# Cross-attention prologue in four groups of two tiles, with work moved between engines

**Profile.** How to read it: one execution, slowest core, us unless ns; L and a number is a source line. 1 busy time by engine, 2 the same in 40 slices (tenths; PEclk the granted TensorE clock), 3 DMA queues, 4 the chain that set the end, 5 groups by cost and what they waited for, 6 DMA issues and landing times.

```text
span 311.7 us, 5483 instructions; the slowest of 8 cores (308.9 to 311.7 us)
## 1 busy us (share of the span) xinstructions
PE 264.9 (85%) x1904; PEld 224.3 (72%) x1904; DVE 206.1 (66%) x624; ACT 151.1 (48%) x360; POOL 164.0 (53%) x155
## 2 busy tenths in 40 slices
PE   0695779595979999979987999979999979997996
PEld 0464675374867777767986999867777767986996
DVE  1357694786667776788487755666768688487361
ACT  1465711343757484837642352576665646811220
POOL 1135750359086868672054358377878773045350
PEclk9999579687999999999997999999999999996999
DMA  6999500000000000005020000340000000000101
GB/s 158 206 300 316 199 11 0 0 1 3 0 0 2 9 2 11 1 12 202 11 71 4 3 0 2 116 155 0 12 1 10 0 8 2 11 9 2 34 1 50
DMA packets 9634, 15.08 MB, mean 48 GB/s; under 512 B 1326, under 2 KB 8123, under 8 KB 9608
## 3 DMA queue, kind: packets, MB, share of 16 engines
q1 hardware_dynamic: 9464, 14.62, 15.6%
q0 software_dynamic: 144, 0.13, 0.3%
HBM read 13.56 MB, written 0.66 MB: 46 GB/s over the span
## 4 chain that ended last, share of the span: by engine, by line
PE 32%; DVE 23%; POOL 21%; issue 14%; ACT 4%; DMA 4%; SPq 1%; POOLq 0%; DVEq 0%; ACTq 0%
PE ps L1056 11%; POOL rn L477 9%; POOL w_lo L508 4%; DMA xq<-x_seq 4%; POOL w_hi L505 3%; PE ps L1066 3%; DVE probs L1379 3%; PE ps L983 3%; PE ps L930 2%; DVE rot L1332 2%; PE ps L1001 2%; DVE rot L1337 2%; PE ps L913 2%; DVE ssum L1317 2%; PE ps L876 1%
## 5 line engine op out<-in xcount | busy, mean ns | idle before, releaser
L477 POOL TENSOR_TENSOR rn<-ssum,minus_half 128x8 f32<-128x8 f32 x21 | 35.7, 1698 | 26.9 <-DVE ssum L1321 26.7
L913 PE MATMUL ps<-attn_hi_sb,xT 128*128 128x512 f32 x128 | 47.5, 421 | 1.5 <-DVE onorm L1402 1.5
L1379 DVE CUSTOM_DVE_ANT_0 probs<-ps,mask_sb,rn 128x256 f32<-128x256 f32 x80 | 33.7, 479 | 19.9 <-PE ps L956 19.9
L546 POOL TENSOR_TENSOR hidl<-hid,hidh 114x256 fp32r<-114x256 f32 (+3 forms) x24 | 21.2, 884 | 47.3 <-DVE hidh L1477 47.3
L695 ACT ACTIVATE probs<-probs,minus_max 128x256 f32<-128x256 f32 x80 | 39.6, 497 | 12.0 <-DVE minus_max L1379 11.7
L913 PEld LDWEIGHTS ps<-attn_hi_sb,xT 128*128 128x128 f32 x128 | 24.8, 194 | 11.0 <-DVE onorm L1402 4.1
L1056 PE MATMUL ps<-hnTh,w_hi 128*114 128x256 f32 (+3 forms) x96 | 31.2, 325 | 1.1 <-DVE hnTl L1464 1.1
L1056 PE MATMUL ps<-hnTh,w_lo 128*114 128x256 f32 (+3 forms) x96 | 29.9, 311 | 0.0
L1056 PE MATMUL ps<-hnTl,w_hi 128*114 128x256 f32 (+3 forms) x96 | 29.8, 310 | 0.0
L743 ACT ACTIVATE gel<-ps,cols 114x256 f32<-114x256 f32 (+3 forms) x24 | 12.7, 528 | 34.2 <-PE ps L1056 29.5
L930 PE MATMUL ps<-ident,rot 128*128 128x128 f32 x168 | 22.0, 286 | 7.3 <-ACT sq L673 6.1
(11 more groups left out here) (160 smaller groups left out, 679.7 us busy)
## 6 DMA issues: line engine op xcount, KB each, us to landing
attn_w<-wqkv SPq DMA_DIRECT2D x2, 1536.0 KB, 14.0
w_flat<-w SPq DMA_DIRECT2D x2, 1364.0 KB
w_in<-w SPq DMA_DIRECT2D x2, 570.0 KB
xq<-x_seq SPq DMA_DIRECT2D x2, 512.0 KB, 8.8
attn_w<-wo SPq DMA_DIRECT2D x2, 512.0 KB, 9.6
rows<-rows SPq DMA_DIRECT2D x1, 769.0 KB
xw<-xw SPq DMA_DIRECT2D x1, 768.0 KB, 8.5
state<-x_own SPq DMA_DIRECT2D x1, 768.0 KB, 16.3
```

Source lines behind the costliest of these rows:

```text
L477: pool.tensor_tensor(rn[:, t % 2, c], ssum[:, c], minus_half[:, 0:H], ALU.pow).then_inc(inverted, 1)
L546: pool.tensor_tensor(hidl[0:MW[m], m, 0:width], hid[0:MW[m], m, 0:width], f32(hidh[0:MW[m], m, 0:width]), ALU.subtract).then_inc(hid_lo, 1)
L913: mm = pe.matmul(bank[:, :], xT[:, a, c, at:at + P], wqkv_s[b][:, c, i * INNER:(i + 1) * INNER], start=(c == n == 0), stop=(c == DC - 1 an ...
L1379: dve.tensor_tensor_reduce(out=probs[:, a, i, :], in0=score_of(a, i), in1=mask, scale=rn[:, t % 2, H + h:H + h + 1], scalar=-MASKED, op0=A ...
```

**Starting point.**

| | before |
|---|---|
| timed, median of 2 | 319.98 us (318.1 to 321.86) |
| the profiled execution | 314.21 us |
| span of its slowest core | 311.7 us (308.9 to 311.7) |
| PE busy | 264.9 us, 85% |
| DVE busy | 206.1 us, 66% |
| POOL busy | 164.0 us, 53% |
| ACT busy | 151.1 us, 48% |

**Computes.**

```python
xn = layernorm(x, eps=1e-5)                                  # no gain, no shift
qh = split_heads(layernorm(xn  @ wq, gamma, beta, eps=1e-6)) # 16 heads of 16
kh = split_heads(layernorm(ctx @ wk, gamma, beta))
vh = split_heads(layernorm(ctx @ wv, gamma, beta))
q = relu(qh) + 1e-6;  k = (relu(kh) + 1e-6) * mask;  v = vh * mask
kv = einsum('bhnd,bhne->bhde', k, v)
z = 1 / (einsum('bhnd,bhd->bhn', q, k.sum(-2)) + 1e-6)
att = einsum('bhnd,bhde,bhn->bhne', q, kv, z).reshape(b, -1, 256)  # no transpose back
x = x + tanh(g0) * layernorm(att @ dense_w + dense_b, gamma, beta)
x = x + tanh(g1) * ffn_block(layernorm(x, eps=1e-5))         # two layers
```

**Modification.**

- x comes in four pieces of two tiles, with tokens already in the order that the attention's output wants: in partition (i, a) of tile m lies token 16a + 8i + m. The weights wq come ahead of wk and wv; own rows of x come after wqkv.
- x is no longer normalised. It is transposed as it is, and its mean is taken out of the weights: PE forms the column means of wq, DVE subtracts them (`wq_c`). The variance of x enters the second norm as its epsilon.
- The context's norm, features and products stand between the groups. Features go straight to `qTs`; groups attend and divide one by one, for all 16 heads.
- The dense layer's bias is put into PSUM by a matmul with the identity, ahead of att. Two tiles share one bank.
- The pairs of tiles go through both norms one by one; the third pair does so within the first attention step. The halo's factor is put on two small tiles of POOL instead of on the tile by ACT.
- POOL scales the rotary tables in parts (DVE did), adds beta pair by pair, and splits the weights one by one. DVE rotates the keys of tiles 0 and 1 (POOL rotated those of tile 1). The split of wo moves to t = 2, in both layers. Sums of squares have two buffers.

```diff
-XG = QT // 2
+XG = 2
+NXG = QT // XG
@@ load
+            load_x(0)
+            sp.dma_start(ident[:, :], ident_in).then_inc(d_ident, 16)
+            sp.dma_start(xw[:, :, 0:D], xw_in[:, :, 0:D]).then_inc(d_xw, 16)
+            sp.dma_start(ctx_sb[:, :], ctx_in).then_inc(d_ctx, 16)
+            load_x(1)
+            sp.dma_start(xw[:, :, D:3 * D], xw_in[:, :, D:3 * D]).then_inc(d_xkv, 16)
+            sp.dma_start(kv_rows[:, :, :], kv_rows_in.partition_broadcast(CTX)).then_inc(d_kv_rows, 16)
+            sp.dma_start(cols[:, :], cols_in).then_inc(d_cols, 16)
+            load_x(2)
+            load_x(3)
@@ POOL
+            def scale_tables(l, tiles, done):
+                pool.wait_ge((d_tab, d_tab1)[l], 16)
+                pool.wait_ge(folded, 1)
+                for i in range(2):
+                    part = tab[:, l, tiles, i, :, :]
+                    scale = row("qk_scale", HD, (l * 2 + i) * HD).unsqueeze(1).unsqueeze(1)
+                    ins = pool.tensor_tensor(part, part, scale.to_broadcast((P, tiles.stop - tiles.start, 2, HD)), ALU.mult)
+                ins.then_inc(done, 1)
-            split_attn(0, (2, 1, 0))
+            split_attn(0, (1,))
+            add_beta((0, 1))
+            split_attn(0, (0,))
+            scale_tables(0, slice(0, 2), tab_ready)
+            split_attn(0, (2,))
+            inverse_std("lno", 0, rs_done["lno"])
...
+                    if t == 1:
+                        if l == 0:
+                            scale_tables(0, slice(2, T), tab_ready)
+                            inverse_std("lno", 2, rs_done["lno"])
+                    if t == 2:
                         split_attn(l, (3,))
+                    if t == T - 1 and l + 1 < LAYERS:
+                        scale_tables(l + 1, slice(0, T), tab1_ready)
@@ ACT
             x_in(0)
+            copy_ctxT()
             x_in(1)
+            q_in(0)
+            x_in(2)
+            q_in(1)
+            q_out(0)
+            x_in(3)
+            q_in(2)
+            q_out(1)
...
+            round_attn(0, 0, 2)
+            q_in(3)
+            q_out(2)
+            q_out(3)
+            round_attn(0, 2, 3)
             round_output(0)
@@ PE
+            def mean_of_weights():
+                pe.wait_ge(d_xw, 16)
+                pe.wait_ge(means_set, 1)
+                for c in range(DC):
+                    mm = pe.matmul(ps[7][:, 0:D], mean_w[:, :], xw[:, c, 0:D], start=(c == 0), stop=(c == DC - 1))
+                mm.then_inc(weights_mean, 1)
+            def set_dense_b(k):
+                pe.wait_ge(d_rows, 16)
+                for t in range(k * YG, (k + 1) * YG):
+                    pe.matmul(y_bank(t), ident[:, :], row("dense_b", D), start=(t % YG == 0), stop=False)
-                    pe.wait_ge(ones_set, 1)
-                    mm = pe.matmul(y_bank(t), ones[0:1, :], row("dense_b", D, parts=1), start=False, stop=True)
@@ DVE
+            def centre_weights():
+                dve.wait_ge(weights_mean, 1)
+                dve.tensor_tensor(wq_c[:, :, :], xw[:, :, 0:D], ps[7][:, 0:D].unsqueeze(1).to_broadcast((P, DC, D)),
+                                  ALU.subtract).then_inc(wq_centred, 1)
             y_stats(0)
             centre(0)
+            residual(0)
             y_stats(1)
-            residual(0)
             centre(1)
-            y_stats(2)
...
@@ DVE, step(l, t)
                 row_max(l, t, 1)
+                if l == 0 and t == 1:
+                    y_stats(2)
+                    centre(2)
...
+                if l == 0 and t == 1:
+                    residual(2)
                 normalise_keys(l, t + 1)
```

More of the change, by code:

```diff
@@ L215, in program @@
         xq = sb("xq", [P, QT, D], over="kL")
[L216 to L219, removed]
+        xT_all = sb("xT_all", [P, DC, S], over="probs")
+        qn = sb("qn", [P, 2 * XG, D], over="onorm")
         qTs = sb("qTs", [P, DC, QT, P], over="values")
-        att = sb("att", [P, XHN, QT, XD], over="pT")
+        att = sb("att", [P, XH, QT, XD], over="pT")
         attT = sb("attT", [P, DC, XHN, ROWS_OF_HEAD], over="kH")
@@ L240, in program @@
             "d_ctx d_xw d_rows d_cols d_own d_dense d_blocks d_small d_attn_w d_output_w d_tab d_ffn_w d_out")
-        d_xq = sems("d_xq0 d_xq1")
+        d_xq = [sem(f"d_xq{k}") for k in range(NXG)]
+        d_xkv = sem("d_xkv")
+        d_kv_rows = sem("d_kv_rows")
+        d_ident = sem("d_ident")
+        d_tab1 = sem("d_tab1")
         d_shifted = [sem(f"d_shifted{t}") for t in range(T)]
@@ L317, in v_bank, with hT_bank, xT_bank, xqT_bank @@
             return ps[6] if t else ps[1]
+        def hT_bank(t):
+            return ps[6] if t else ps[1]
         def linv_bank(t):
             return ps[4] if t + 1 < T else ps[5]
[L323 to L330, removed]
+        def xT_bank(k):
+            return ps[4 + k % 2]
+        def xqT_bank(k):
+            return ps[4 + k % 2]
+        def attend_bank(k, j):
+            return ps[((0, 7), (1, 6))[k % 2][j]]
+        def att_bank(n):
+            return ps[(4, 5, 0)[n]]
         def y_bank(t):
-            return ps[(0, 1, 2, 3, 7, 4)[t]][:, 0:D]
+            return ps[(2, 3, 7)[t // YG]][:, t % YG * D:(t % YG + 1) * D]
         def group_width(g):
@@ L597, in x_in, with round_attn @@
             def x_in(k):
[L598 to L602, removed]
+                act.wait_ge(xT_ps, k + 1)
+                act.activation(xT_all[:, :, k * XG * P:(k + 1) * XG * P], xT_bank(k)[:, :].rearrange("p (c t) -> p c t", c=DC),
+                               ACT.Copy).then_inc(xT_ready, 1)
             def q_in(k):
-                normalise("lnq", k, lambda j: queries_bank(k, j // 2)[:, (j % 2) * D:(j % 2 + 1) * D], lambda j: qn[:, j, :])
+                normalise("lnq", k, lambda j: ps[k][:, j * D:(j + 1) * D], lambda j: qn[:, k % 2 * XG + j, :])
             def q_out(k):
[L609 to L618, removed]
+                act.wait_ge(xqT_ps, k + 1)
+                act.wait_ge(d_cols, 16)
+                for c in range(DC):
+                    act.activation(qTs[:, c, k * XG:(k + 1) * XG, :],
+                                   xqT_bank(k)[:, c * D:(c + 1) * D].rearrange("p (j t) -> p j t", j=XG),
+                                   ACT.Relu, bias=col("q_beta", c), scale=col("q_gamma", c)).then_inc(relu_ready, 1)
+            def round_attn(l, first=0, last=3):
                 act.wait_ge(d_attn_w, (l + 1) * 16)
-                for loaded, hi, _ in attn_parts()[0:3]:
+                for loaded, hi, _ in attn_parts()[first:last]:
                     act.activation(hi, loaded, ACT.Copy).then_inc(attn_hi, 1)
@@ L749, in _ @@
             copy_hT(0, 1)
-            act.wait_ge(y_centred, T)
             square_k(0, 0)
+            square_k(0, 1)
+            square_q(0, 1)
+            round_q(0, 1)
             inner_input(1)
+            copy_v(0, 0)
+            copy_v(0, 1)
+            round_k(0, 0)
+            copy_hT(0, 2)
+            round_k(0, 1)
+            copy_v(0, 2)
             for l in range(LAYERS):
@@ L756, in _ @@
                     act.preload_act_table_set("natural_log_exp_and_others")
[L757 to L769, removed]
+                    square_k(l, 1)
+                    copy_v(l, 1)
+                    square_q(l, 1)
+                    round_q(l, 1)
+                    round_k(l, 1)
+                    copy_v(l, 2)
                 for t in range(1, T - 1):
@@ L831, in queries @@
-            def queries(k):
-                pe.wait_ge(d_xw, 16)
-                for i in range(2):
-                    pe.wait_ge(xT_ready, 2 * k + i + 1)
-                    for jj in range(2):
-                        for c in range(DC):
-                            mm = pe.matmul(queries_bank(k, i)[:, jj * D:(jj + 1) * D], xnT[:, k, i, c, jj * P:(jj + 1) * P],
-                                           xw[:, c, 0:D], start=(c == 0), stop=(c == DC - 1))
-                    mm.then_inc(queries_ps, 1)
@@ L841, in transposes_q @@
-            def transposes_q(k):
-                for i in range(2):
-                    for jj in range(2):
-                        pe.wait_ge(normed["lnq"], XG * k + 2 * i + jj + 1)
-                        for c in range(DC):
-                            mm = pe.transpose(xqT_bank(k, i)[:, c * D + jj * P:c * D + (jj + 1) * P],
-                                              qn[:, 2 * i + jj, c * P:(c + 1) * P], ident[:, :])
-                    mm.then_inc(xqT_ps, 1)
-            def attend(s):
+            def queries(k):
+                pe.wait_ge(wq_centred, 1)
+                pe.wait_ge(xT_ready, k + 1)
+                for j in range(XG):
+                    for c in range(DC):
+                        mm = pe.matmul(ps[k][:, j * D:(j + 1) * D], xT_all[:, c, (k * XG + j) * P:(k * XG + j + 1) * P],
+                                       wq_c[:, c, :], start=(c == 0), stop=(c == DC - 1))
+                mm.then_inc(queries_ps, 1)
@@ L858, in attend @@
+            def attend(k):
```

(60 more changed lines are left out.)

302 lines of the change are left out of this document (160 added, 142 removed).

**After the run.** Run time went down by 1.3%.

The changed kernel took 313.47 us (median of 11 runs, 311.09 to 317.01) where the kernel before took 317.84 us beside it (10 runs): a ratio of 0.9872 with a 95% interval of 0.9828 to 0.9916. It is faster by 1.3%, about 4 us where some 11 to 13 were forecast. In some executions of either kernel the cores of one die run at a lower clock and the time is longer: the ratios leave these out and the medians do not, and five of the seven executions of the kernel before that were timed beside four of the experiments (median 319.71 us) are of this kind, the other two taking 312.37 and 314.95 us. Beside the two other experiments the kernel before took 314.94 us. The gain is of the same size as such differences, so the experiments are read by their traces first.

The account below looks back on a forecast made before the run. Until the first scores, a chain through DVE, POOL, ACT and PE was taken to bound the kernel. First scores 14 to 15 us earlier, less 3 and 1 to 2, net about 11, gave 307 us, range 299 to 314.

Parts of the forecast that it names:

- That the prologue is a chain of waits: Until the first scores, the kernel is a chain through DVE, POOL, ACT and PE, not a full engine.
- Att complete at 35 to 37 us: Prologue: four groups remove the wait for all eight tiles, so att completes at 35 to 37 us, 7 to 8 earlier.
- The rounding of two weight parts: Prologue, last group: it still waits behind this rounding; att was put at 35 to 37 us with that included.
- The dense stage and the first residual, 3 to 4 us: After att: no bias matmuls, residual(0) no longer behind statistics of tiles 2 and 3; 3 to 4 us gained.
- From the first h to the first scores, 3 us: Key rotation leaves POOL (2.7 us), queries stop waiting for the last centring, DVE's queue limits; some 3 us gained.
- The third pair in the first step, 3 us off: First attention step: the third pair's norm and residual, 4.4 us of DVE, now sit there; 3 us given back.
- The split of wo filling a gap, with the tables' scaling 1 to 2 us: POOL: wo split at t=2 fills only a 2.3 us gap, layer 1's scaling precedes a needed split; 1 to 2 us lost.
- The sum of the forecast: Whole kernel: first scores 14 to 15 us earlier, less 3 and 1 to 2; net about 11 us, 307 us.
- The strongest way to the other side: Prologue: loads no sooner, q_in(3) waits until about 33, att no earlier, 4.4 and 3.5 us exposed; 327 us, chance 0.03.

**Why the prediction was right in its direction and wrong in its size.**

The main cause of the outcome: the rebuilt prologue brings the first scores of the first attention step 7.0 us forward (78.1 to 71.2 us on the median core), not 14 to 15, and the work moved out of it makes that step 4.6 us longer (15.0 to 19.6 us), not 3. Most of what is missing in the prologue is missing when att, the attention's output, is complete: at 42.1 us, where 35 to 37 were forecast. On its way there DVE waits 4 to 6 us for other engines, and its last small addition is blocked by a split of weights on POOL. With POOL held until that addition is done, the stretch from the last group's statistics to att complete took 9.9 us instead of 12.4 and the kernel 309.2 us instead of 313.5. With the third pair of tiles back ahead of the first attention step, that step took 14.75 us again, and the time from att's transposes to the second step's scores fell from 47.8 to 46.1 us. With both of these and most of the bias matmuls in PE's earlier waits the kernel took 307.5 us. Lengths that are called core by core are worked out on each core, and the median of the eight is given.

Point by point:

- **That the prologue is a chain of waits and that the kernel gets faster** held. The ratio is 0.987, clear of no change.
- **Att complete at 35 to 37 us, a gain of 7 to 8, failed.** It was at 42.1 us, a gain of 0.8. This is the step that carries most of the error. The forecast gave DVE some 20 us of work and put its waits at nothing. The work was right: 19.5 us on the median core from the first statistics of queries to att complete, 2.2 us of them the block. But these statistics start at 17.5 us in both kernels, so dropping the norm of x brought nothing at the front: the first group waits for the centred weights, for PE's transposes of the next group, and for the context's statistics ahead of it. And in the stretch behind them, 24.2 us long, DVE stands idle for 4.0 to 6.3 us. The rounding of two weight parts, which the forecast had the last group wait behind, held nothing up: on all eight cores ACT was through with it 0.3 us before POOL's part of that group's norm, the power of the variance, was there. Letting the first group of queries through ahead of the context's statistics won 2.4 us at the front, of which none was left when att's transposes began. At the end of the stage the last addition took 2.6 us instead of 0.42 on six of eight cores, and 1.54 on the two others.
- **The dense stage and the first residual, 3 to 4 us, was right only in part.** From the transposes of att to the first transpose of h, the input of layer 0, 14.0 us became 10.7, although the residual itself grew from 0.88 to 1.72 us beside POOL's addition of beta. But the bias matmuls were taken as gone; the trace has twelve, and most of them now stand ahead of att's transposes, which begin 1.0 to 3.0 us after att is complete (0.06 us before). Counted from att complete, core by core, 1.7 us are left of the gain. With eight of the twelve put into PE's earlier waits, POOL held as above and the third pair put back, that gap was 0.05 us.
- **From the first h to the first scores, 3 us,** measured 3.9 (21.2 us became 17.3), but mostly not by the reason given. With the third pair of tiles put back ahead of the first step, and the rotation of the keys still off POOL, this stretch took 20.7 us core by core, where it was 20.8 before the change and 17.4 after. So the number agrees because the third pair has left the stretch, and that is paid for in the next one; the rotation and the rest of the moved work brought little that can be seen here.
- **The third pair in the first step, 3 us off, had the right direction and too small a size:** 4.6 us. The forecast took 3 us of DVE's 4.4. On core 0 the step grew by 5.0 us, and the trace shows 2.3 us more of waiting on PE (1.14 to 3.45 us) and then 2.6 us of half clock, 16 transposes in 3.65 us instead of 1.94 and 16 weighing matmuls in 1.98 instead of 1.09. The clock was not in the forecast.
- **The split of wo filling a gap, with the tables' scaling 1 to 2 us, failed as a cost.** Steps 2 to 4 take 30.9 us in both kernels, and POOL still waits 2.47 us for DVE in the step that has the new split. Moving the split back won nothing (314.3 us). From the second step's scores to the end both kernels need 216 to 217 us on the median, so at most half a microsecond is left for the scaling of layer 1's tables; this was not tried by itself.
- **The sum of the forecast does not come out as it was written.** Its gains of 7 to 8, 3 to 4 and 3 us make 13 to 15, not 14 to 15; less 3 and less 1 to 2 that is 8 to 11 us, of which it took the upper end; and 11 us off the 319.98 us of the kernel before is 309 us, not 307.
- **The strongest way to the other side,** att no earlier and the moved work exposed, came true in its first half on the slowest core (43.7 us there, 43.6 before), for another reason than slow loads: the second group's x landed at 11.5 us instead of 14.1. The dense stage and the stretch to the scores kept the kernel ahead all the same.

What stays open: the first group's wait at the front, 17.5 us in both kernels, was shortened by no edit that lasted, so what would bring att to 35 to 37 us is not known. The size of the gain is not firm either. The timed ratio makes it about 4 us. In the executions of the changed kernel that the ratio counts, the median core took 307.3 to 308.8 us, and in the eight such of the kernel before beside the experiments it took 309.4 to 311.2 us, a difference of about 2 us, and the medians of the two traces are 1.8 us apart. Which of the two sizes holds, and why the ratios and the spans differ, is not shown.

**What to carry to other kernels.**

When small work moves into another engine's gaps, look at what runs beside it: on DVE a quick addition from SBUF to SBUF next to a long POOL instruction costs what is left of the POOL instruction, and a wait that kept POOL back by half a microsecond won three. Work moved off a prologue into a loop's first step is paid there if its engine is the one PE waits for, and once more in PE's clock: 4.4 us of DVE's work made PE wait 2.3 us longer and then cost 2.6 us at half clock. Ask of each gap not how long it is but who ends it. When a stage's length comes out as forecast, look whether the reason did too: here 3 us were won in one stretch by work that went into the next. Judge such an edit on all cores by the length of the stretch that it touches, because the same code reached the end of att at 41.0 to 42.8 us from one execution to another, and the timed ratio of the changed kernel, 0.987, is not the 0.994 of the spans in its traces.

**What the hardware showed that I had not expected.**

- DVE's addition of a constant, 128x512 in fp32 from SBUF to SBUF, takes 0.42 us alone and up to 2.62 us when a POOL subtraction of 2.35 us starts just before it; where the subtraction had begun 1.1 us before, it takes 1.54 us. The POOL instruction keeps its length. The record counts the blocked time as busy time of DVE, so it shows as no wait anywhere. The Trainium skill (SBUF — State Buffer, who interferes with whom) says that DVE with two SBUF inputs also contends with a GpSimd instruction that reads SBUF. The trace agrees: the residual x1 * r + state, with two inputs from SBUF, takes 1.72 us for two beside POOL's addition of beta and 0.88 us without it. That one was read from the traces and not tried by an edit.
- DVE's last step of the division, a multiplication that reads PSUM and one tile in SBUF, keeps its 0.76 us for two beside the same POOL splits.
- After a wait of 3.45 us PE's next 32 matmuls ran at about half speed on six of eight cores, with a granted clock of 0.50 (1.2 GHz); after 1.14 us in the same place they ran at full speed, at 1.00, on all eight. After a wait of 2.98 us in the prologue it went either way in one and the same execution: four cores kept 1.00, four fell to 0.50, and eight matmuls took 1.89 us or 2.9 to 3.6 us. It is part of what sets the cores apart: from the first statistics of queries to att complete it is 23.5 us on the four that kept their clock and 24.9 to 25.2 us on the others. Twelve bias matmuls took 2.75 us on the two cores where the addition ahead of them was blocked for 1.1 us only, and 3.18 to 4.74 us on the six where it was blocked for 2.2.
